# Relation layer of a graph kernel: two loops over the edges become one, and ScalarE takes half of the weighted rows

## The chip, the cores and the metric

One core of one Trainium2 chip. The metric is the device time of one execution in microseconds (us); the kernel before took 2720.02 us (median of 3 runs, 2719.59 to 2724.94).

## The reference

Four graph layers work on 3125 nodes with 128 features and 53125 edges sorted by destination (about 17 for each node). Only the fourth, the relation layer, matters here. In short:

```
h        = relu(layernorm(x))
H[r]     = h @ W[r]                                  # 4 relations, 4 heads of 32
e        = leaky(a_src[type, src] + a_dst[type, dst], 0.2)   # per edge and head
top      = segment_max(e, dst)
p        = exp(e - top[dst])
out      = segment_sum(p * H[type, src], dst) / segment_sum(p, dst)
x        = x + layernorm(h + bias + out)
```

The maximum and the sums are taken for each destination, relation and head, so four sums and 16 denominators are kept for each node; the node step divides and adds them.

## The kernel before

Edges lie in 416 tiles of 128 (one edge for each partition). A step takes G = 8 tiles (1024 edges), so a sweep has M = 52 steps. Each engine runs its own in-order program; `passes_loop` gives each a list of stages with a lag: in tick t an engine does stage (lag, f) for step t - lag, in the order of the list. Semaphores join the engines; `done(step)`, `free(step)` and `prev_done(step)` are the counts for "this step's", "the step two back" and "the step one back". Tiles named two-fold are double buffers.

Because edges are sorted, two tiles in a row (a pair) touch a window of V = 24 nodes (3 groups of 8) at most, and four tiles (a quad) a window of QV = 36. A one-hot of the node in the window turns look-ups and segment sums into matmuls.

The relation layer makes two sweeps:

- `relation_scores`. SP loads the indices, the windows of destination scores (`win`) and the rows of relative node numbers. GpSimd gathers 8 x 128 rows of 132 floats from `h_table` (L651, `gather_rows`), and SP spills them to memory in order. TensorE looks up the destination term (L1824, 24 small matmuls into `ps_q`), VectorE adds and applies the slope (L1892 to L1900), splits the score into three bf16 parts (L1907 to L1913) and marks what does not match (L1886). TensorE turns the tags (L1832, 8 transposes), ScalarE copies them out of PSUM (L1806), and TensorE spreads them (L1841, six matmuls of 512 columns): row (node, type, head), column edge, with -1e30 added where the edge is not of that row. VectorE takes the maxima (L1919, two reduces of 1536) and updates `top` (L1927). After the sweep `top` goes to `top_table` (L1942 to L1951).
- `relation_edges` reads the spilled rows in order, looks up the maxima (L2040), makes exp(e - top) (L2081 to L2029), the one-hots (L2075, L2077) on VectorE, the weights by type (`placed`, L2013) and the weighted rows (`msg`, L2007) on GpSimd, and sums with fp32 matmuls: `placed` (L2050) and `msg` (L2055, 96 columns). VectorE adds the sums to `z` and `acc4` (L2095, L2098), four windows for each step.

`relation_nodes` follows and is not touched. In `relation_scores` the PE program has the stages `[(2, spread_tags), (0, look_up), (1, turn_tags)]`.

Of the kernel before, what the change touches and what calls it, by code (L numbers as in the profile page):

```python
# [25 lines left out]
P = 128  # L26
N = 3125
NB = -(-N // P)
# [3 lines left out]
G = 8  # L32
# [32 lines left out]
LC = RH + 1  # L65
BIG = 1e30
# [72 lines left out]
def prepare(nc, d, r):  # L139

    with Memory(nc) as mem:
# [6 lines left out]
        type_row = mem.sb("type_row", [QN, 4 * P], I16)  # L148
        pair_f = mem.sb("pair_f", [QN, 2, 2])
# [12 lines left out]
        count = mem.sb("count", [P, 3])  # L162
        dst_f = mem.sb("dst_f", [P, T])
# [16 lines left out]
        def _(sp):  # L180
# [9 lines left out]
            sp.dma_start(d["ed_table"][NP:NX, :], zero[:, :].bitcast(BF16)[:, 0:PARTS * LC]).then_inc(stored, 16)  # L190
# [9 lines left out]
            sp.dma_start(d["type_row"].rearrange("(a e) -> a e", e=4 * P), type_row[:, :]).then_inc(stored, 16)  # L200
            sp.wait_ge(key_done, 1)
            sp.dma_start(d["key"], key_i[:, :]).then_inc(stored, 16)
            sp.wait_ge(stored, 128)
# [11 lines left out]
        def _(dve):  # L215
            link = chain(dve, order)
            dve.memset(r.eps[:, :], EPS)
            link(dve.memset(zero[:, :], 0.0))
# [16 lines left out]
            link(last)  # L235
            dve.sem_inc(rel_made, 1)
# [32 lines left out]
            link(dve.tensor_scalar(count[:, 2:3], count[:, 1:2], 1.5, 1.0, ALU.is_gt, ALU.add))  # L269
# [1400 lines left out]
def relation_select(dve, r, values, picked, m, step, sem_done, sem_sum, tmp):  # L1670

    hot = r.type_hot[:, bass.ds(m * G, G), :]
    dve.tensor_tensor(tmp[:, :, :, :], values.rearrange("p g (r h) -> p g h r", r=R),
                      hot.unsqueeze(2).to_broadcast([P, G, H3, R]), ALU.mult).then_inc(sem_done, 1)
    dve.wait_ge(sem_done, done(step))
    dve.tensor_reduce(picked[:, :, :], tmp[:, :, :, :], AX.X, ALU.add).then_inc(sem_sum, 1)
    dve.wait_ge(sem_sum, done(step))

def load_groups(nc, engine, kind, r, m, u0, count):  # L1680

    _, groups = nc.values_load_multi_w_load_instructions(r.pair_group[0:1, bass.ds(m * HALF + u0, count)],
                                                         engines=[kind], min_val=0, max_val=NG - 1)
    return groups

def relation_scores(nc, d, r):

    with Memory(nc) as mem:  # L1690
        idx = mem.two("idx", [P, G], I32)
        type_f, typed = mem.sb("type_f", [P, T]), mem.sem("typed")
        rows = mem.two("rows", [P, G, ROW])
        rel_row = mem.two("rel_row", [V, G * P], I16)
        mixed = mem.two("mixed", [MIX, G * P], I16)
        hot_t = mem.two("hot_t", [V, G * P], BF16)
        win = mem.two("win", [V, HALF, PARTS * LC], BF16)
        tmp = mem.sb("tmp", [P, G, H3, R])
        picked, total, slope, gated, rest = (mem.sb(n, [P, G, H3]) for n in ("picked", "total", "slope", "gated", "rest"))
# [5 lines left out]
        look_rung = mem.sb("look_rung", [V, 1])  # L1705
        best = mem.two("best", [P, GW, G // 2])
        top = mem.two("top", [P, GX])
        top_rows, top_rest = mem.sb("top_rows", [P, 4, P]), mem.sb("top_rest", [P, 4, P])
        top_parts = mem.sb("top_parts", [P, 4, GN, PARTS, LC], BF16)
        ps_q = mem.ps("ps_q")  # L1710
        look = ps_q[:, 0:G * LC].rearrange("p (g c) -> p g c", g=G)
        ps_b = mem.ps("ps_b", [TAG, G * P], BF16)
        ps_m = [mem.ps(f"ps_m{n}", [P, GW * CHUNK]) for n in range(2)]
# [4 lines left out]
        rows_in, reset_done = [mem.sem(f"rows_in{k}") for k in range(2)], mem.sem("rows_reset_done")  # L1718
        spill_out = [mem.sem(f"spill_out{k}") for k in range(2)]
        (hot_t_done, look_done, mis_done, mul_done, pick_done, add_done, slope_done, gate_done, e_done, split_done, tag_done, tag_turn_done,  # L1720
         tag_copy_done, spread_done, best_done, part_done, spill_done) = map(
            mem.sem, ("hot_t_done", "look_done", "mis_done", "mul_done", "pick_done", "add_done", "slope_done", "gate_done", "e_done", "split_done",
                      "tag_done", "tag_turn_done", "tag_copy_done", "spread_done", "best_done", "part_done", "spill_done"))
        (ticket, moved, cleared, made, top_ready, top_turned, top_copied, top_split, stored, pass_ticket, rung_back) = map(
            mem.sem, ("ticket", "moved", "cleared", "made", "top_ready", "top_turned", "top_copied", "top_split", "stored", "pass_ticket", "rung_back"))
# [3 lines left out]
        def _(sp):  # L1729
            def load(m, k, pair, step, q):  # L1730
                if isinstance(m, int):
                    sp.wait_ge(add_done, free(step))
                else:
                    sp.wait_ge(rows_in[k], rows_count(m - 2, k))
                sp.dma_start(idx[k][:, :], d["key"][:, bass.ds(m * G, G)]).then_inc(idx_in[k], 16)
                sp.wait_ge(hot_t_done, free(step))
                sp.dma_start(rel_row[k][:, :], d["rel_row"][bass.ds(m * (G * P), G * P)].partition_broadcast(V)).then_inc(rel_in[k], 16)
                groups = load_groups(nc, sp, mybir.EngineType.SP, r, m, 0, HALF)
                sp.wait_ge(look_done, free(step))
                for u in range(HALF):  # L1740
                    base = sp.snap(((groups[u] + q * GW) * GN) % NP)
                    sp.dma_start(win[k][:, u, :], d["ed_table"][bass.ds(base, V), :]).then_inc(win_in[k], 16)
# [111 lines left out]
        def _(dve):  # L1854
# [74 lines left out]
            def first_maxima(m, k, pair, step, q):  # L1929
                half_maxima(m, k, step, q, 0)  # L1930
# [507 lines left out]
```

## Time and profile before

| | |
|---|---|
| median of 3 runs | 2720.02 us |
| profiled execution, time / span | 2731.82 us / 2730.1 us |
| prepare and the first three layers | 0 to 1757 us of the span |
| `relation_scores` | about 1757 to 2330 us |
| `relation_edges` | about 2330 to 2642 us |
| `relation_nodes` and the end | 2642 to 2730 us |
| busy over the span | PE 70%, DVE 64%, POOL 54%, ACT 35% |

### The profile page before, as it was taken

The numbers are of one execution on the slowest core, as the hardware profiler recorded it, in microseconds if no ns is written. First come the engines' busy times: TensorE is split into PE (matmuls) and PEld (weight loads), VectorE is DVE, ScalarE is ACT, GpSimd is POOL, SyncE is SP. The second block draws the span as 40 slices with busy tenths as digits, with TensorE's granted clock in tenths as the row PEclk, the third lists the DMA queues.
The fourth block names the chain that finished last, engine by engine and source line by source line (L and its number), as shares of the span: only waits on it lengthen the run. The fifth ranks groups of instructions, "written<-read, shape, count | busy, mean of one in ns | idle before, by whom it ended". The sixth has DMA issues, their size and how long they took to land. (4 is left out here: it accounts for less than half of the span.)

```text
span 2730.1 us, 48707 instructions
## 1 busy us (share of the span) xinstructions
PE 1908.9 (70%) x12117; PEld 1345.8 (49%) x12117; DVE 1737.2 (64%) x4374; ACT 968.0 (35%) x1867; POOL 1480.0 (54%) x1442
## 2 busy tenths in 40 slices
PE   3899999987467676656599996444444444499973
PEld 1788878774345454434355654212222221499861
DVE  5777777775666666666743323356666666367668
ACT  2665655643633333332576674201011010111110
POOL 2777777755377777776301000177777775444442
PEclk9555565555755556665799998755555555555555
DMA  4343334325121121111756561544344343233310
GB/s 136 117 116 112 115 112 115 112 86 180 57 57 56 56 56 55 56 55 46 267 184 187 174 216 54 114 114 120 116 115 119 115 117 97 69 114 111 109 64 24
DMA packets 194259, 293.02 MB, mean 107 GB/s; under 512 B 83623, under 2 KB 133154, under 8 KB 193942
## 3 DMA queue, kind: packets, MB, share of 16 engines
q1 hardware_dynamic: 147606, 182.31, 21.4%
q0 software_dynamic: 46592, 109.98, 14.7%
q8 instruction: 28, 0.46, 0.1%
q14 instruction: 33, 0.27, 0.0%
HBM read 224.20 MB, written 67.93 MB: 107 GB/s over the span
## 5 line engine op out<-in xcount | busy, mean ns | idle before, releaser
L651 POOL DMA_INDIRECT rows<-row_table,idx x416 | 411.4, 989 | 170.5 <-issue 131.9
L651 POOL DMA_INDIRECT rows<-h_table,idx x416 | 401.6, 965 | 135.8 <-issue 130.4
L651 POOL DMA_INDIRECT kv<-kv_table,idx x416 | 398.9, 959 | 136.0 <-issue 135.6
L764 PE MATMUL ps_a<-key_hot,low_hot 128*128 128x396 bf16 (+1 forms) x832 | 327.2, 575 | 142.3 <-DVE grid L773 142.1
L1625 PE MATMUL ps<-t,counts 128*128 128x384 bf16 x1875 | 310.4, 330 | 25.9 <-DVE t L1638 19.6
L1602 ACT ACTIVATE counts<-raw,scale 128x2560 bf16<-128x2560 uint8 (+1 forms) x105 | 228.6, 2196 | 95.4 <-PE ps L1625 91.0
L764 PEld LDWEIGHTS ps_a<-key_hot,low_hot 128*128 128x128 bf16 x832 | 107.9, 141 | 308.1 <-DVE grid L773 160.3
L1625 PEld LDWEIGHTS ps<-t,counts 128*128 128x128 bf16 x1875 | 184.2, 98 | 152.6 <-ACT counts L1602 18.8
L750 ACT ACTIVATE apart<-iota_lo,lows 128x128 f32<-128x128 f32 x832 | 254.4, 388 | 3.4
L740 DVE TENSOR_SCALAR key_hot<-iota,keys 128x396 bf16<-128x396 int16 (+1 forms) x832 | 244.3, 364 | 12.9
L1806 ACT ACTIVATE tagged_t<-ps_b 12x1024 bf16<-12x1024 bf16 x52 | 52.7, 1014 | 516.7 <-PE ps_b L1832 516.7
L754 ACT ACTIVATE low_hot<-apart 128x1024 bf16<-128x1024 f32 x104 | 109.9, 1057 | 337.2 <-PE ps_a L764 335.1
L1841 PE MATMUL ps_m<-tagged_t,spread 76*128 76x512 bf16 x312 | 151.7, 625 | 103.6 <-ACT tagged_t L1806 66.1
L2055 PE MATMUL ps_s<-typed,msg 128*128 128x96 f32 x832 | 194.0, 428 | 13.7 <-POOL msg L2007 13.7
L942 PE MATMUL ps_q<-q_win,hot_t 36*128 36x128 f32 x832 | 176.9, 395 | 20.9 <-ACT hot_t L920 13.4
L2055 PEld LDWEIGHTS ps_s<-typed,msg 128*128 128x128 f32 x832 | 181.4, 331 | 18.9 <-POOL msg L2007 17.3
L1919 DVE TENSOR_REDUCE best<-ps_m 128x6 f32<-128x1536 f32 x104 | 181.7, 1747 | 0.1
L942 PEld LDWEIGHTS ps_q<-q_win,hot_t 36*128 36x128 f32 x832 | 161.7, 295 | 26.9 <-issue 18.7
L952 PEld LDWEIGHTS ps_s<-hot,msg 128*128 128x128 f32 x832 | 169.7, 301 | 9.2 <-issue 9.2
L1824 PE MATMUL ps_q<-win,hot_t 24*128 24x17 bf16 x1248 | 41.9, 172 | 187.4 <-DVE gated L1896 154.3
L1393 DVE TENSOR_TENSOR pre<-rows,ps_e 128x1024 f32<-128x1024 f32 x52 | 63.5, 1222 | 161.2 <-DMA rows<-row_table,idx 156.2
L1659 DVE TENSOR_REDUCE total<-ps 128x512 f32<-128x1536 f32 (+1 forms) x21 | 33.3, 1587 | 201.5 <-PE ps L1625 201.5
(355 smaller groups left out, 3224.7 us busy)
## 6 DMA issues: line engine op xcount, KB each, us to landing
raw<-a_bytes SPq DMA_DIRECT2D x90, 640.0 KB, 4.1
spill<-rows SPq DMA_DIRECT2D x52, 528.0 KB, 2.7
rows<-spill SPq DMA_DIRECT2D x52, 528.0 KB, 3.7
a_bytes<-grid SPq DMA_DIRECT2D x6, 1792.0 KB, 15.2
a_bytes<-grid SPq DMA_DIRECT2D x6, 1408.0 KB, 13.2
kv<-kv_table,idx POOLq DMA_INDIRECT x416
rows<-row_table,idx POOLq DMA_INDIRECT x416, 2.5
rows<-h_table,idx POOLq DMA_INDIRECT x416
```

The source lines that it names most:

```text
L651: pool.indirect_dma_start(rows[:, j, :], None, table, bass.IndirectOffsetOnAxis(idx[:, j:j + 1], 0)).then_inc(rows_in, 16)
L740: last = dve.tensor_scalar(a.key_hot[k][u][:, j, :], r.iota16[:, 0:a.width], a.keys[k][:, u * QE + j:u * QE + j + 1], None, ALU.is_equal)
L750: last = act.activation(a.apart[:, j * P:(j + 1) * P], r.iota_lo[:, :], ACT.Square, bias=a.lows[k][:, j:j + 1])
L754: act.activation(a.low_hot[k][:, :], a.apart[:, :], ACT.Relu, bias=1.0, scale=-1.0).then_inc(a.low_done, 1)
L764: last = pe.matmul(a.ps[u][:, 0:a.width], a.low_hot[k][:, (u * QE + j) * P:(u * QE + j + 1) * P], a.key_hot[k][u][:, j, :], start=j == 0, ...
L942: last = pe.matmul(ps_q[:, j * P:(j + 1) * P], hot_t[k][:, j * P:(j + 1) * P], q_win[k][:, j // QE, :], start=True, stop=True)
L952: pe.matmul(ps_s[k][:, u * QV:(u + 1) * QV], msg[k][:, j, :], hot[k][:, j, :], start=j % QE == 0, stop=j % QE == QE - 1)
L1602: act.activation(counts[i][:, :, 0:width * P], plane, ACT.Copy, scale=scale[:, :]).then_inc(cast_done, 1)
L1625: last = pe.matmul(to[:, j * CHUNK:j * CHUNK + PARTS * P], counts[i][:, s_, j * P:(j + 1) * P], t[apply % 2][:, i * RING + s_, :], start=i ...
L1841: last = pe.matmul(ps_m[half][:, g * CHUNK:(g + 1) * CHUNK], spread[:, g, :], tagged_t[k][:, half * CHUNK:(half + 1) * CHUNK], start=True, ...
L1919: dve.tensor_reduce(best[k][:, :, half * 2:half * 2 + 2], ps_m[half][:, :].rearrange("p (g u e) -> p g u e", g=GW, u=2), AX.X, ALU.max).th ...
L2055: last = pe.matmul(ps_s[k][:, u * R * V:(u + 1) * R * V], msg[k][:, j, :], typed[k][:, j, :], start=j % 2 == 0, stop=j % 2 == 1)
```

## The change

`relation_scores` and `relation_edges` become one function, `relation_sweep`, on a new `sweep_loop` whose body holds four ticks, with four slots (SLOTS) for the gathered rows. The spill, the second reading of the rows and `top_table` are gone. The maximum of a step's windows is complete once the next step has been seen, so the tail of the work follows three and four ticks behind. Each tick now has, by engine and in this order:

```
DVE  top_starts(2) first_maxima(2) messages(4) turned_hot(0) tall_starts(3) last_maxima(2)
     make_tall(3) scores(1) sum_starts(4) split(1) mismatch(1) make_hot(3) gaps(3) accumulate(4)
ACT  messages(4) members(2) typed_hot(3) copy_tags(1) exps(3)
PE   spread_first(2) spread_last(2) sums(4) find(3) look_up(0) turn_tags(1)
POOL gather(0)
SP   load(0)
```

The number is the lag. What is new or different: the look-up's one-hot has 96 rows (node and type), so that the destination term comes selected; the maxima are taken in six units of 512 columns, and PSUM has a ring of four banks for them; ScalarE turns each unit into a bf16 one-hot (`members`); `make_tall` splits `top` in three parts and `find` fetches it with 24 matmuls; the sums use the window of 36 nodes, so a `msg` matmul has 144 columns in place of 96 and there are two windows for each step in place of four; `typed_hot` is made on ScalarE; and the weighted rows are made for four of the eight tiles by one VectorE product and for the other four by 16 scaled copies on ScalarE. `acc4` and `z` are cleared by ScalarE ahead of the sweep. `prepare` makes one more row of data (`typed_row`) and a check whether a node's edges reach too far; if they do, or if more than one pass is needed, the sweep runs three times.

```diff
+SLOTS = 4
+SPAN = 1 << 12
+UNITS = 2 * GW
...
+            macro = pair_rf[:, :, :].rearrange("p (m u) k -> p k m u", u=HALF)
+            dve.tensor_reduce(first[:, :], macro[:, 0, :, :], AX.X, ALU.min)
+            link(dve.tensor_reduce(last_group[:, :], macro[:, 1, :, :], AX.X, ALU.max))
+            dve.tensor_tensor(late[:, 0:M - 2], last_group[:, 0:M - 2], first[:, 2:M], ALU.is_ge)
+            link(dve.tensor_tensor(late[:, M - 2:2 * M - 5], last_group[:, 0:M - 3], first[:, 3:M], ALU.is_ge))
+            dve.tensor_scalar(count[:, 2:3], count[:, 1:2], 1.5, None, ALU.is_gt)
+            link(dve.tensor_reduce(again[:, :], late[:, :], AX.X, ALU.max))
+            link(dve.tensor_tensor(again[:, :], again[:, :], count[:, 2:3], ALU.max))
+            link(dve.tensor_scalar(count[:, 2:3], again[:, :], 2.0, 1.0, ALU.mult, ALU.add))
...
+                for u in range(HALF):
+                    sp.dma_start(win[k][:, u, :], d["ed_table"][bass.ds(bases[u], V), :].rearrange("v (r c) -> (v r) c", r=R)).then_inc(win_in[k], 16)
...
+            def gather(m, s, pair, step, q, c):
+                k = s % 2
                 pool.wait_ge(idx_in[k], pair * 16 + 16)
+                pool.wait_ge(msg_done, step + 1)
+                pool.wait_ge(rest_done, step + 1)
+                gather_rows(pool, rows[s], d["h_table"], idx[k], rows_in[s], ticket)
...
+            def members(m, s, pair, step, q, c):
+                act.wait_ge(find_done, free(step))
+                for i in range(UNITS):
+                    half, g = divmod(i, GW)
+                    act.wait_ge(best_done, step * UNITS + (i + 5))
+                    act.activation(member[s % 2][:, g, half * CHUNK:(half + 1) * CHUNK], ps_m[(s * UNITS + i) % 4][:, :], ACT.Relu,
+                                   bias=1.0, scale=10.0 / BIG).then_inc(member_done, 1)
...
+            def typed_hot(m, s, pair, step, q, c):
...
+                for j in range(G):
+                    last = act.activation(apart[:, j, :], typed_window, ACT.Square, bias=shift[k][:, j:j + 1])
+                last.then_inc(apart_done, 1)
+                act.wait_ge(apart_done, done(step))
+                act.wait_ge(seg_done, free(step))
+                act.activation(typed[k][:, :, :], apart[:, :, :], ACT.Relu, bias=1.0, scale=-1.0).then_inc(typed_done, 1)
...
+            def exps(m, s, pair, step, q, c):
+                k = s % 2
+                act.wait_ge(gap_done, step + (SLOTS + 1))
+                act.activation(fall[k][:, :, :], gap[k][:, :, :], ACT.Relu).then_inc(fall_done, 1)
...
+                act.activation(power[k][:, :, :], fall[k][:, :, :], ACT.Exp, scale=-1.0).then_inc(exp_done, 1)
...
+            def messages(m, s, pair, step, q, c):
+                k = s % 2
+                act.wait_ge(exp_done, done(step))
+                act.wait_ge(seg_done, free(step))
+                for j in range(QE, G):
+                    for h in range(H3):
+                        part = slice(h * (P // H3), (h + 1) * (P // H3))
+                        last = act.activation(msg[k][:, j, part], rows[s][:, j, part], ACT.Copy, scale=power[k][:, j, h:h + 1])
+                last.then_inc(rest_done, 1)
...
+            def spread_units(s, step, units):
+                for i in units:
+                    half, g = divmod(i, GW)
+                    pe.wait_ge(member_done, step * UNITS + (i + 1))
+                    pe.matmul(ps_m[(s * UNITS + i) % 4][:, :], spread[:, g, :], tagged_t[s % 2][:, half * CHUNK:(half + 1) * CHUNK],
+                              start=True, stop=True).then_inc(spread_done, 1)
...
+            def spread_first(m, s, pair, step, q, c):
+                pe.wait_ge(tag_copy_done, done(step))
+                pe.wait_ge(mis_done, done(step))
+                spread_units(s, step, range(4))
+
+            def spread_last(m, s, pair, step, q, c):
+                spread_units(s, step, range(4, UNITS))
+
+            def find(m, s, pair, step, q, c):
+                k = s % 2
+                pe.wait_ge(tall_done, done(step))
+                pe.wait_ge(member_done, step * UNITS + (UNITS + 4))
+                ahead = min(2, M - 1 - m) if isinstance(m, int) else 2
+                pe.wait_ge(own_done, step + (ahead + 3))
+                for j in range(G):
                     for g in range(GW):
...
+                        last = pe.matmul(found[:, j, :], member[k][:, g, j * P:(j + 1) * P],
+                                         tall_parts[k][:, (j // 2) * GW + g, :, :].rearrange("p n h -> p (n h)"), start=g == 0, stop=g == GW - 1)
+                last.then_inc(find_done, 1)
+
+            def sums(m, s, pair, step, q, c):
+                k = s % 2
+                pe.wait_ge(place_done, done(step))
+                pe.wait_ge(hot_done, done(step))
+                pe.wait_ge(sum_added, step * 2 + 3)
...
+                pe.wait_ge(msg_done, step + (SLOTS + 1))
+                pe.wait_ge(rest_done, step + (SLOTS + 1))
+                pe.wait_ge(typed_done, done(step))
...
+                    last = pe.matmul(ps_s[k][:, u * R * QV:(u + 1) * R * QV], msg[k][:, j, :], typed[k][:, j, :], start=j % QE == 0, stop=j % QE == QE - 1)
+                last.then_inc(seg_done, 1)
+            sweep_loop(pe, r, ((look_done, 2), (tag_turn_done, 2), (spread_done, 2 * UNITS), (find_done, 2), (seg_done, 2)),
+                       [(2, spread_first), (2, spread_last), (4, sums), (3, find), (0, look_up), (1, turn_tags)])
...
+            def gaps(m, s, pair, step, q, c):
+                k = s % 2
+                dve.wait_ge(find_done, done(step))
+                if not isinstance(m, int) or m + 3 < M:
+                    dve.wait_ge(look_done, step + 6)
+                dve.tensor_reduce(peak[:, :, :], found.rearrange("p g (n h) -> p g h n", h=H3), AX.X, ALU.add).then_inc(peak_done, 1)
...
+                dve.tensor_tensor(gap[k][:, :, :], known, score[s][:, :, :], ALU.subtract).then_inc(gap_done, 1)
```

## Rows read from the trace of the kernel before

**Rows 1.** Busy time of each engine in two stretches of the relation layer.
```profile
core 0: us, PE busy (x) PEld busy (x) DVE busy (x) ACT busy (x) POOL busy (x), PEclk, DMA share, GB/s
1757.00:2330.00 573.00, 250.32 (x1980) 111.10 (x1980) 377.26 (x960) 53.47 (x56) 410.28 (x429) 0.50 0.38 110
2330.00:2642.00 312.00, 269.80 (x2912) 254.10 (x2912) 197.88 (x684) 38.54 (x157) 132.68 (x107) 0.50 0.32 100
```

**Rows 2.** Groups by line: busy us, mean ns, idle before.
```profile
L651 POOL DMA_INDIRECT rows<-h_table,idx x416 | 401.6, 965 | 135.8 <-issue 130.4 <-DMA idx<-key 5.4
...
L1886 DVE TENSOR_SCALAR tagged_t<-mixed,rung 28x1024 bf16<-28x1024 int16 x52 | 24.9, 478 | 3.2
...
L1919 DVE TENSOR_REDUCE best<-ps_m 128x6 f32<-128x1536 f32 x104 | 181.7, 1747 | 0.1
```

**Rows 3.** Timeline of `relation_scores`: start, us, engine, line, [idle before].
```profile
1783.63 0.18 DVE L1907 TENSOR_SCALAR tagged<-e 128x32 bf16<-128x32 f32 x1
...
1784.35 0.19 DVE L1913 TENSOR_TENSOR tagged<-rest,tagged 128x32 bf16<-128x32 f32 x1
...
1794.88 1.07 PE L1832 MATMUL ps_b<-ident,tagged 128*76 128x128 bf16 x8 [0.65 <-DVE tagged L1913]
...
1796.07 1.01 ACT L1806 ACTIVATE tagged_t<-ps_b 12x1024 bf16<-12x1024 bf16 x1 [9.27 <-PE ps_b L1832]
...
1797.22 1.46 PE L1841 MATMUL ps_m<-tagged_t,spread 76*128 76x512 bf16 x3 [1.28 <-ACT tagged_t L1806]
...
1799.64 0.39 DVE L1927 TENSOR_TENSOR top<-top,best 128x3 f32 x2 [0.24 <-DVE best L1919]
```

**Rows 4.** Timeline of `relation_edges` on PE and ACT.
```profile
2450.10 0.80 PE L2040 MATMUL ps_q<-win,hot_t 24*128 24x17 bf16 x24
...
2450.83 0.82 PE L2050 MATMUL ps_s<-hot,placed 128*16 128x24 f32 x16
...
2453.87 0.23 ACT L2025 ACTIVATE fall<-gap 128x32 f32<-128x32 f32 x1 [4.04 <-DVE gap L2086]
...
2454.13 0.23 ACT L2029 ACTIVATE power<-fall 128x32 f32<-128x32 f32 x1
...
2460.96 0.80 PE L2040 MATMUL ps_q<-win,hot_t 24*128 24x17 bf16 x24
```

**Rows 5.** Timeline of the attention layer on PE and ACT, same clock.
```profile
310.62 3.47 PE L952 MATMUL ps_s<-hot,msg 128*128 128x36 f32 x16
314.02 1.13 PE L955 MATMUL ps_s<-hot,weight 128*9 128x36 f32 x16
315.08 3.78 PE L942 MATMUL ps_q<-q_win,hot_t 36*128 36x128 f32 x16
318.79 2.82 PE L764 MATMUL ps_a<-key_hot,low_hot 128*128 128x396 bf16 x8
...
303.96 2.45 ACT L750 ACTIVATE apart<-iota_lo,lows 128x128 f32<-128x128 f32 x8
306.44 1.06 ACT L754 ACTIVATE low_hot<-apart 128x1024 bf16<-128x1024 f32 x1
307.59 1.15 ACT L917 ACTIVATE apart<-quad_row,neg_rung 36x1024 f32<-36x1024 int16 x1
```

**Rows 6.** Groups by line of the nearest shapes elsewhere.
```profile
L867 DVE TENSOR_TENSOR hot<-const,rel 128x288 f32<-128x288 f32 x52 | 23.4, 451 | 0.0
...
L2311 ACT ACTIVATE out<-ps 128x512 f32<-128x512 f32 x25 | 14.9, 597 | 23.2 <-PE ps_a L2305 23.2
...
L1213 DVE TENSOR_TENSOR x_nodes<-x_nodes,c 128x512 f32<-128x512 f32 x6 | 4.2, 692 | 0.2
```

**Rows 7.** Timeline: first scores of `relation_scores`, first of `relation_edges`, its last sum.
```profile
1782.73 0.19 DVE L1892 TENSOR_TENSOR total<-rows,picked 128x32 f32<-128x32 f32 x1 [4.70 <-DMA rows<-h_table,idx]
...
2345.73 0.38 ACT L2021 ACTIVATE terms<-e 128x32 f32<-128x32 f32 x2 [13.34 <-DVEq L611]
...
2641.49 0.26 DVE L2098 TENSOR_TENSOR acc<-acc,ps_s 128x96 f32 x1
```

More of the change, by code:

```diff
@@ L1680, in load_groups, with load_starts @@
[L1680 to L1687, printed above, removed]
+def load_starts(nc, kind, table, m, u0, count, most):
+    _, starts = nc.values_load_multi_w_load_instructions(table[0:1, bass.ds(m * HALF + u0, count)], engines=[kind], min_val=0, max_val=most)
+    return starts
@@ L1807, in _ @@
[L1807 to L1811 removed]
+                act.wait_ge(spread_done, step * UNITS + UNITS)
+                act.activation(tagged_t[s % 2][TAG0:TAG, :], ps_b[TAG0:TAG, :], ACT.Copy).then_inc(tag_copy_done, 1)
@@ L1902, in split @@
-            def split(m, k, pair, step, q):
-                e = r.e[:, bass.ds(m * G, G), :]
+                own = r.e[:, bass.ds(m * G, G), :]
+                dve.tensor_tensor(own, own, look[:, :, :], ALU.add).then_inc(own_done, 1)
+                dve.wait_ge(own_done, done(step))
+                dve.wait_ge(rows_in[s], slot_count(m, s))
+                dve.tensor_tensor(total[:, :, :], rows[s][:, :, P:ROW], own, ALU.add).then_inc(add_done, 1)
+                dve.wait_ge(add_done, done(step))
@@ new lines, in accumulate @@
+            def accumulate(m, s, pair, step, q, c):
+                k = s % 2
+                if isinstance(m, int) and m == 0:
+                    dve.wait_ge(wiped, c * 2 + 2)
+                dve.wait_ge(seg_done, done(step))
+                for u in range(2):
+                    z = r.z[0:RH, bass.ds(starts_of[4][u], QV)]
+                    dve.wait_ge(z_added, step * 2 + (u + 1))
+                    dve.tensor_tensor(z, z, ps_s[k][0:RH, (2 * R + u) * QV:(2 * R + u + 1) * QV], ALU.add).then_inc(z_added, 1)
+                    a = r.acc4[:, :, bass.ds(starts_of[4][u], QV)]
+                    dve.wait_ge(sum_added, step * 2 + (u + 5))
+                    dve.tensor_tensor(a, a, ps_s[k][:, u * R * QV:(u + 1) * R * QV].rearrange("p (r w) -> p r w", r=R), ALU.add).then_inc(sum_added, 1)
@@ L2114, in relation_nodes @@
+            sweep_loop(dve, r, [(semaphore, 2) for semaphore in two] + [(msg_done, SLOTS), (gap_done, SLOTS)],
+                       [(2, top_starts), (2, first_maxima), (4, messages), (0, turned_hot), (3, tall_starts), (2, last_maxima), (3, make_tall), (1, scores), (4, sum_starts),
+                        (1, split), (1, mismatch), (3, make_hot), (3, gaps), (4, accumulate)], next_pass, next_cycle)
 def relation_nodes(nc, d, r, out, rows, load):
```

592 lines of the change are left out of this document (289 added, 303 removed).

## The prediction

> **What bounds the kernel now.** I read the stage table first, then the groups by line, then the timelines. The relation layer's two sweeps take 573 and 312 us [rows 1]. In the first no engine computes all the time: DVE is busy for 377 of 573 us. What sets its pace is GpSimd's gather: 416 gathers at 401.6 us busy and 135.8 us of gaps, mostly "issue", make 537 us, 10.3 us for each of 52 steps [rows 2]. The second sweep is TensorE's: 270 busy of 312 us, and from one look-up to the one two steps on 10.86 us pass, 5.4 us a step [rows 1, 4]. Both sweeps run at a clock of 0.50 (1.2 GHz), the second although PE is busy nearly throughout [rows 1]. The end of the span is a plain sequence of stages, so what the sweeps lose or gain the kernel does.
>
> **What goes.** 312 us of the second sweep, with its look-ups, row reads and about 16 us before its first activation [rows 7]. GpSimd's share stays 10.3 us a tick, a floor of 52 x 10.3 = 537 us. If only that counted, 350 us would be won. It does not: what the second sweep did now lies in the same tick, in fixed order.
>
> **TensorE's work in a tick.** Spread: six units of 512 columns; three take 1.46 us, 0.43 each, 2.6 in all [rows 3]. Sums of `placed`, 36 columns: 16 fp32 instructions like the attention layer's, 1.06 us from one start to the next group's [rows 5]. Sums of `msg`, 144 columns, no row: 36 columns take 3.40 us for 16 (the load is the limit), 128 columns 3.71 us, 0.232 each [rows 5]. From the latter in proportion to the columns 0.26 each, 4.2 us; the lower bound is the 3.7 itself, the upper 4.2 plus the 3.4 of loads that no longer hide, 7.6. I take 4.2, since loads do hide behind longer matmuls in those rows. Look-up: 24 matmuls, 0.73 us to the next group [rows 4]; 12 columns for 17 and 96 rows for 24. `find`: 24 with 128 rows and 12 columns. Turn: 1.07 us [rows 3]. For `find` I take the look-up's 0.73 us too; the upper bound is the pitch of the turns, whose load is 128 rows by 76 columns, 0.11 us each, so 24 x 0.11 = 2.6 us [rows 3]. I choose 0.73 since the shape loaded, 128 columns of bf16, is the look-up's but for its rows. The sum is 2.6 + 1.06 + 4.2 + 0.73 + 0.73 + 1.07 = 10.4 us, no more than GpSimd's.
>
> The Trainium skill ("TensorE: Matmul & The Clock Gate", section "LDWEIGHTS (loading the stationary operand)") says that a weight load's time goes by its columns and that the number of rows does not matter. By it `find` costs what the look-up does; were it to go by rows, the tick would be 3 us longer, the fourth rival. No row here has a 128-row bf16 load of 128 columns in front of so short a matmul, so the trace does not settle it.
>
> **ScalarE's work in a tick.** One scaled copy of 32 elements with its factor from memory is in no row. Eight activations of 128 elements with a bias from memory take 2.45 us, 0.306 each [rows 5]; 1024 elements take 1.06 us and 32 take 0.23, 0.83 ns an element [rows 4, 5], so 96 fewer save 0.08: 0.226 each. Lower bound 0.15, the pitch of two activations of 32 elements without that operand (0.38 for two less the 0.23 of one) [rows 7]; upper 0.32, one alone (0.23) plus what a bias from memory adds (1.15 against 1.06) [rows 4, 5]. I take 0.226: sixteen in order 3.7 us. Members: six of 512 columns from PSUM, 0.60 alone [rows 6], 0.52 in a row. `typed_hot`: 8 x 0.32 + 1.2 + 0.2 = 4.0. Tag copy 1.01 [rows 3], exps 0.5 [rows 4]. Sum 3.7 + 3.2 + 4.0 + 1.0 + 0.5 = 12.4 us.
>
> **VectorE's work in a tick.** Six reduces of 512: 1.75 us for 1536 [rows 2] is about 0.15 plus 1.04 ns an element, 0.68, 0.65 in order: 3.9. Four updates of `top` in two pairs, each after a gap of about 0.24: 1.3 [rows 3]. Half of the weighted rows 0.69 [rows 6] and `placed`, with a gap, 1.1 together. `make_hot` 0.42 [rows 6]. `split`, four dependent operations from 1783.63 to 1784.54, 0.9 [rows 3]. By that pitch of 0.22: scores 0.65, `make_tall` 1.6, `gaps` 0.9. The two 1024-column marks (`turned_hot`, `mismatch`) 0.41 to 0.45 each in order, 0.48 alone [rows 2]. Accumulate, two windows, 1.15. Sum 12.8 us.
>
> All three lie above GpSimd's 10.3 us, and they wait for one another.
>
> **The chain through a tick.** PE's order ends with `turn_tags` and begins with `spread_first`, which needs the tag copy in between; and `spread_last` (units 4 and 5) stands ahead of `sums`. Unit 4 needs a bank back, so ScalarE must have made member 0, and ScalarE's order puts `messages` first, which need the weights of `exps`, which follow the tag copy. So, from the end of the tag copy:
>
> exps 0.55; sixteen copies 3.7; members 0 and 1, 1.1; to PE 0.14 and unit 5, 0.43; sums 1.06 + 4.2; find and look-up 1.46; turns 1.07; to ScalarE and back with the tag copy 0.12 + 1.01 + 0.14. That is 15.0 us. PE stands about 3.1 us before unit 4 in every tick, from its unit 3 (1.7 us after its start) to 4.9 us. The copies' other side is hidden: if VectorE did all eight tiles, it would pay 0.6 us more there, and the chain 3.7 less.
>
> VectorE alongside: first reduce 0.6 us after PE's start, through `first_maxima` 3.2, messages 4.3, turned 4.7, `last_maxima` (waits for unit 5, which comes at 6.0) 7.5, `make_tall` 9.1, own score 9.5; PE is ready for `find` at 11.1. `gaps` wait for the look-up until 12.8 and end at 13.7, accumulate ends at 14.8. So VectorE has 1.6 us to spare ahead of `find` and 0.8 at the end. The gather of four steps ahead starts when the copies end, 4.3 us into the tick, and lands about 1 us into the next, 8 us early: GpSimd, its queue and SP's window loads are hidden as long as a tick is over 10.3 us. Smaller window packets and the wider one-hot row lie there too.
>
> To the 15.0 I add 0.2 for the loop's turn: in the second sweep the chained PE work of 5.2 us took 5.4 [rows 4]. A tick is 15.2 us.
>
> **The sum.** The first scores come 26 us into the stage (1782.7 less 1757) [rows 7], the next three wait for gathers; with VectorE's 9.5 us ahead of the scores in a tick, tick 4 starts at 49 us. Ticks 4 to 51 are full: 48 x 15.2 = 730. Ticks 52 to 55 lack the early stages: 14.5 + 12.8 + 11 + 10.5 = 49. The layer's sweep is 828 us against 885 (573 + 312). ScalarE's clearing of `acc4` (about 11 us for 13312 elements at 0.83 ns) hides in the first 26 us. `prepare` gets eight small chained operations at about 0.22, 2 us, on its path; its extra product and transfer are hidden behind its loads. Net -57 + 2 = -55 us: the profiled execution goes from 2731.8 (span 2730.1) to 2677, and the median, which lies 11.8 lower, from 2720 to **2665 us**. Break-even is a tick of about 16.3 us.
>
> **Rivals.**
> - Scaled copies do not overlap (0.32 each, 5.1 us in a tick; the slower side). Tick 16.6, sweep 49 + 797 + 54 = 900, with prepare +17: 2737 us. For it: the operand from memory; against it: the eight squares in order. It decides from about 0.30 a copy on.
> - VectorE is the bound. Its ten register loads a tick and its waits have no row; if they cost 0.2 us each where nothing hides them, own score comes at 11.1 and its spare time is gone; at 0.35 each the tick is 16.3 to 16.8, 2715 to 2745 us. Against it: before, the four loads of a step left only gaps of 0.24 [rows 3].
> - The clock rises to 2.4 GHz, or the copies take 0.15 each. PE's 10.4 us halve in the first case, VectorE's 12.8 stay: tick 13.2, 2665 - 51 x 2.0 = 2563 us; in the second tick 14.0, 2604. Against the clock: 0.50 at nearly full busy time.
> - Weight loads go by rows: `find` 2.6 us and the 96-row look-up 1.9, +3.0 us a tick: 2665 + 51 x 3.0 = 2818 us. Against: the shape loaded has as many columns as the look-up's.
> - The change doesn't do what it says: the sweep runs three times, some 4300 us. The 416 gathers show one pass [rows 2], and two steps apart lie about 60 nodes, so 1 in 100.
>
> **How the numbers follow.** My case (tick 14.6 to 15.9, own range 2634 to 2700) 0.50; VectorE 0.16; copies 0.12; clock or fast copies 0.12; loads by rows 0.07; others, such as several queues late together, 0.03. Faster by over 0.2% (0.2% is about what a measurement here can tell) 0.66, from my case, the fast one and a quarter of VectorE's; within 0.2%, 0.07, from VectorE's and the copies' edges; slower 0.27. The range takes in the fast-copy case, and above the copies' and VectorE's: 2595 to 2760.
>
> **What would show it.** A repeat of about 15.2 us between unit 0s; ScalarE with sixteen copies in about 3.7 us, just ahead of the members; PE idle for about 3 us before unit 4, released by ScalarE's member, and 1.3 us before unit 0, released by the tag copy; no wait of VectorE for rows; `find` in 0.7 us; `msg` sums in 4.2 us; PEclk 0.50. Wrong would be: a wait of PE for `tall` or own score before `find` (VectorE bound), a wait of VectorE for gathered rows, or a clock above 0.5.

## The result and the profile after

The changed kernel takes 2743.41 us (median of 4 runs, 2736.25 to 2744.58) against 2721.46 us (2719.59 to 2724.94) for the kernel before: a ratio of 1.0071, 95% interval 1.0053 to 1.009. It is slower by 22 us, and it was forecast to be 55 us faster. The profiled execution took 2743.47 us, with a span of 2741.6.

The stage table places it. The layer's sweep runs from about 1736 to 2653 us of the span, 917 us, where the two sweeps of before took 573 and 312 [rows 1]. The stages ahead of it ended some 21 us earlier in this profile than in that of before, although nothing in them but `prepare` was changed (this profiled execution of before, 2731.82 us, lay itself 10 us above the kernel's median); so the profile shows +32 us for the sweep and the medians +22 for the kernel.

The windows of the kernel after: the whole sweep, and two stretches of 2 us in a tick that begins at 2181.00.
```profile
core 0: us, PE busy (x) PEld busy (x) DVE busy (x) ACT busy (x) POOL busy (x), PEclk, DMA share, GB/s
1736.00:2653.00 917.00, 520.01 (x4888) 371.10 (x4888) 570.42 (x1970) 650.07 (x1823) 409.45 (x431) 0.60 0.20 47
...
2189.00:2191.00 2.00, 2.00 (x10) 2.00 (x9) 1.30 (x8) 1.97 (x7) 1.39 (x3) 0.50 0.23 37
2191.00:2193.00 2.00, 1.69 (x47) 1.47 (x46) 1.17 (x7) 1.89 (x7) 1.54 (x2) 0.97 0.30 68
```
No engine is busy throughout: ScalarE leads with 650 of 917 us, 71%, and VectorE, busy for 62%, looks harmless. The clock is no longer 0.50 all through but 0.60: after PE had been busy for all of 2189 to 2191 at 0.50 (1.2 GHz) it stood at 0.97, close to 2.4 GHz, from 2191 to 2193.

The length of a tick, read on ScalarE's `fall`, once in each tick, in a timeline of the kernel after:
```profile
2148.45 0.23 ACT L1921 ACTIVATE fall<-gap 128x32 f32<-128x32 f32 x1
2164.64 0.23 ACT L1921 ACTIVATE fall<-gap 128x32 f32<-128x32 f32 x1
2180.88 0.23 ACT L1921 ACTIVATE fall<-gap 128x32 f32<-128x32 f32 x1
2196.78 0.23 ACT L1921 ACTIVATE fall<-gap 128x32 f32<-128x32 f32 x1
2216.28 0.23 ACT L1921 ACTIVATE fall<-gap 128x32 f32<-128x32 f32 x1
```
Three ticks of about 16.1 us and one of 19.5, in which the loop turns. Of the 48 full ticks of the trace the 37 plain ones take 16.03 us on average and the 11 with a jump back to the start of the body 19.50, 16.8 together, where 15.2 was forecast and 16.3 was break-even. 48 full ticks at 1.6 us more are 78 of the 89 us by which the sweep (917) exceeds its forecast (828).

The tick that begins at 2181.00, on PE and ACT:
```profile
2181.00 1.89 PE L1973 MATMUL ps_m<-tagged_t,spread 76*128 76x512 bf16 x4 [1.27 <-ACT tagged_t L1896]
2181.48 3.50 ACT L1935 ACTIVATE msg<-rows,power 128x32 f32<-128x32 f32 x16
2185.00 1.57 ACT L1903 ACTIVATE member<-ps_m 128x512 bf16<-128x512 f32 x3
2185.65 1.09 PE L1973 MATMUL ps_m<-tagged_t,spread 76*128 76x512 bf16 x2 [2.77 <-ACT member L1903]
2186.68 1.14 PE L2003 MATMUL ps_s<-hot,placed 128*16 128x36 f32 x16
2187.75 3.86 PE L2010 MATMUL ps_s<-typed,msg 128*128 128x144 f32 x16
2191.93 0.76 PE L1992 MATMUL ps_q<-tall_parts,member 128*128 128x12 bf16 x24 [0.31 <-DVE e L2068]
2192.55 0.74 PE L1958 MATMUL ps_q<-win,hot_t 96*128 96x4 bf16 x24
2194.56 1.07 PE L1966 MATMUL ps_b<-ident,tagged 128*76 128x128 bf16 x8 [1.27 <-DVE tagged L2088]
```
Nearly every step of the forecast chain is there at its forecast size: sixteen copies in 3.50 us, PE idle for 2.77 us ahead of unit 4, unit 4 at 4.65. But two waits stand in it that the chain did not have: PE waits for VectorE's own score (L2068) ahead of `find`, and for its split (L2088) ahead of the turns.

So VectorE, in a timeline of the same kernel, from the end of one tick to the end of the next; its counterpart of before is [rows 3]:
```profile
2180.66 0.30 DVE L2179 TENSOR_TENSOR acc<-acc,ps_s 128x144 f32 x1
2182.49 1.89 DVE L2097 TENSOR_REDUCE best<-ps_m 128x2 f32<-128x512 f32 x3 [1.52 <-PE ps_m L1973]
...
2184.60 0.46 DVE L2103 TENSOR_TENSOR top<-top,best 128x3 f32 x2 [0.23 <-DVE best L2097]
...
2186.01 0.48 DVE L2057 TENSOR_SCALAR hot_t<-typed_row,look_rung 96x1024 bf16<-96x1024 int16 x1
2187.41 1.89 DVE L2097 TENSOR_REDUCE best<-ps_m 128x2 f32<-128x512 f32 x3 [0.92 <-PE ps_m L1973]
...
2191.68 0.19 DVE L2068 TENSOR_TENSOR e<-e,ps_q 128x32 f32 x1
...
2193.58 0.18 DVE L2082 TENSOR_SCALAR tagged<-score 128x32 bf16<-128x32 f32 x1 [1.14 <-issue]
...
2196.64 0.31 DVE L2179 TENSOR_TENSOR acc<-acc,ps_s 128x144 f32 x1
2201.42 1.89 DVE L2097 TENSOR_REDUCE best<-ps_m 128x2 f32<-128x512 f32 x3 [4.47 <-issue]
```
Three holes of 1.52, 0.92 and 1.14 us stand exactly where `top_starts`, `tall_starts` and `sum_starts` load registers, and one of 4.47 where the loop turns. The second says "PE" and in the tick before "issue" (0.76); the first says "PE", though unit 0 was through by then: its releaser is the event that came last by the profile, not what the engine did. From the end of one tick to the end of the next 15.98 us pass (2180.66 to 2196.64); without the three holes, 3.58 us, VectorE has 12.4 us of its own work, and it has no time to spare. What VectorE's queue did there is in the rows of two source lines of the same kernel (duration in ns, minimum/median/maximum):
```profile
L1688 DVEq FUSED_REGOPS  x464: 64/183/211, 1770.0 to 2631.8; - x155
...
L1688 DVEq TENSOR_LOAD <-top_base x104: 339/344/366, 1769.6 to 2630.6; - x104
...
L2113 DVEq TENSOR_LOAD <-quad_base x52: 526/532/542, 1806.1 to 2640.3; - x52
```
With a further 0.02 for each value (a check of its bounds), one group of four values costs 0.34 + 4 x (0.18 + 0.02) = 1.2 us, and the group of two 0.53 + 2 x (0.19 + 0.02) = 0.95 us: 3.3 us a tick for ten values, where the holes are 3.58. These are not counted as busy time, so no busy share shows them.

### The profile page after: what moved, and what is told of

Its sections match the earlier page's. It is cut to its first block and busy times, and to the rows that moved or that the text cites. A ratio compares the mean times of both kernels' runs of the same rounds, so it can differ in the third digit from the quotient of the medians.

```text
span 2741.6 us, 49607 instructions
## 1 busy us (share of the span) xinstructions
PE 1859.0 (68%) x12113; PEld 1303.5 (48%) x12113; DVE 1729.8 (63%) x4707; ACT 1526.1 (56%) x3477; POOL 1330.5 (49%) x1337
## 5 line engine op out<-in xcount | busy, mean ns | idle before, releaser
L667 POOL DMA_INDIRECT rows<-row_table,idx x416 | 399.9, 961 | 170.1 <-issue 131.7
L2097 DVE TENSOR_REDUCE best<-ps_m 128x2 f32<-128x512 f32 x312 | 196.1, 683 | 158.5 <-PE ps_m L1973 86.2
L1903 ACT ACTIVATE member<-ps_m 128x512 bf16<-128x512 f32 x312 | 177.8, 597 | 121.4 <-DVE best L2097 120.3
L2010 PE MATMUL ps_s<-typed,msg 128*128 128x144 f32 x832 | 190.9, 413 | 4.2 <-issue 4.2
L1973 PEld LDWEIGHTS ps_m<-tagged_t,spread 76*128 76x128 bf16 x312 | 37.3, 120 | 324.8 <-ACT member L1903 223.0
L1935 ACT ACTIVATE msg<-rows,power 128x32 f32<-128x32 f32 x832 | 181.9, 307 | 8.4 <-ACT power L1926 4.0
L958 PE MATMUL ps_q<-q_win,hot_t 36*128 36x128 f32 x832 | 163.7, 373 | 19.2 <-ACT hot_t L936 13.1
L968 PEld LDWEIGHTS ps_s<-hot,msg 128*128 128x128 f32 x832 | 157.4, 280 | 9.2 <-issue 9.2
L958 PEld LDWEIGHTS ps_q<-q_win,hot_t 36*128 36x128 f32 x832 | 148.7, 273 | 24.6 <-issue 18.9
## 6 DMA issues: line engine op xcount, KB each, us to landing
a_bytes<-grid SPq DMA_DIRECT2D x6, 1408.0 KB, 13.4
```

What stands on the lines that cost most here:

```text
L667: pool.indirect_dma_start(rows[:, j, :], None, table, bass.IndirectOffsetOnAxis(idx[:, j:j + 1], 0)).then_inc(rows_in, 16)
L958: last = pe.matmul(ps_q[:, j * P:(j + 1) * P], hot_t[k][:, j * P:(j + 1) * P], q_win[k][:, j // QE, :], start=True, stop=True)
L1903: act.activation(member[s % 2][:, g, half * CHUNK:(half + 1) * CHUNK], ps_m[(s * UNITS + i) % 4][:, :], ACT.Relu, bias=1.0, scale=10.0 / B ...
L1935: last = act.activation(msg[k][:, j, part], rows[s][:, j, part], ACT.Copy, scale=power[k][:, j, h:h + 1])
L1973: pe.matmul(ps_m[(s * UNITS + i) % 4][:, :], spread[:, g, :], tagged_t[s % 2][:, half * CHUNK:(half + 1) * CHUNK], start=True, stop=True). ...
L2010: last = pe.matmul(ps_s[k][:, u * R * QV:(u + 1) * R * QV], msg[k][:, j, :], typed[k][:, j, :], start=j % QE == 0, stop=j % QE == QE - 1)
```

## The experiments

All kernels start from the changed kernel (2743 us); the kernel before stood at 2722.24, 2726.88 and 2722.49 us in the three series. Ratios are to the kernel before of the same series; differences to the changed kernel go across series and are good to some 5 us.

**Where the loads stand.** First: all three groups at the start of the tick.
```diff
-[(2, top_starts), (2, first_maxima), ..., (3, tall_starts), (2, last_maxima), ..., (4, sum_starts), ...]
+[(2, top_starts), (3, tall_starts), (4, sum_starts), (2, first_maxima), ...]
```

> All three groups of register loads of VectorE stand at the start of its tick, ahead of first_maxima, where it waits about 1.5 us for unit 0 anyway. Theory Q (VectorE's own queue sets the pace: the loads ahead of last_maxima cost about 0.9 us and those ahead of split about 1.1 us in every tick): the tick falls by 1 to 2 us, the time from 2743 to between 2640 and 2690 us. Theory C (the chain of the prediction: tag copy, sixteen copies on ScalarE, unit 5, sums, find): VectorE has room before find, so no more than 10 us change.

Second: `sum_starts` alone moved behind `gaps`.
```diff
-... (1, scores), (4, sum_starts), (1, split), (1, mismatch), (3, make_hot), (3, gaps), (4, accumulate)]
+... (1, scores), (1, split), (1, mismatch), (3, make_hot), (3, gaps), (4, sum_starts), (4, accumulate)]
```

> Only the two register loads of accumulate move, from before split to before accumulate. Theory Q: split, turn_tags and the tag copy come 1.1 us earlier and the loads fall where VectorE then waits for unit 0: about 50 us less, 2690 us. Theory C: turn_tags starts when find and look_up end and not when split ends, so less than 10 us change.

Measured: 2782.02 us, 1.022 (1.0192 to 1.0247) and 2751.14 us, 1.0101 (1.0083 to 1.0118). Neither brought a gain, and the first cost 39 us. Timelines of VectorE, first the kernel with all loads at the start:
```profile
2161.02 0.30 DVE L2179 TENSOR_TENSOR acc<-acc,ps_s 128x144 f32 x1
2166.00 1.89 DVE L2097 TENSOR_REDUCE best<-ps_m 128x2 f32<-128x512 f32 x3 [4.67 <-issue]
```
And the kernel with `sum_starts` behind `gaps`:
```profile
2169.87 0.19 DVE L2151 TENSOR_TENSOR gap<-peak,score 128x32 f32<-128x32 f32 x1
2171.34 0.18 DVE L2176 TENSOR_TENSOR z<-z,ps_s 16x36 f32 x1 [1.27 <-issue]
...
2173.79 1.89 DVE L2097 TENSOR_REDUCE best<-ps_m 128x2 f32<-128x512 f32 x3 [1.52 <-issue]
```
The loads keep their length wherever they go, and where only short operations stand ahead of them they are all idle time. I had expected that the wait for PE at the start of a tick would hide them. It is too short: one hole of 4.67 us took the place of 1.52 + 0.92 + 1.14 = 3.58. The three plain ticks between two turns have holes of 4.67, 4.59 and 4.25 us there, 4.5 on average; the changed kernel's three have 3.5 in all. That is 1.0 us a tick or some 46 us in 48, against 39 measured. Where VectorE never waits for another engine, moving its loads among its short operations gains nothing.

**The turn of the loop.** Eight ticks in the body in place of four, so the engines go through the body six times in place of twelve and jump back six times less.
```diff
+BODY = 8
-    head = -(-reach // SLOTS) * SLOTS
+    head = M % BODY
-            with engine.Fori(head // SLOTS, M // SLOTS) as i:
-                for k in range(SLOTS):
+            with engine.Fori(0, (M - head) // BODY) as i:
+                for k in range(head, head + BODY):
```

> The loop body holds eight ticks in place of four, so there are 6 turns of the loop in place of 12. Theory T (each turn back costs VectorE about 3.4 us before its first reduce, since its queue starts anew): 6 x 3.4 = 20 us less, about 2723 us. Rival (the cost goes with the number of instructions that must be fetched, not with the turn): no change, 2743 us.

Measured: 2724.10 us, 1.0001 (0.999 to 1.0012), 19 us less than the changed kernel, 3.2 us for each turn that is gone. Fewer turns are worth nearly the 3.4 us that lie between a tick with a turn and one without, so these are a cost of the turn.

**The copies.** VectorE makes all eight tiles of `msg`, ScalarE none.
```diff
-                for j in range(QE, G):
-                    for h in range(H3):
-                        ...
-                last.then_inc(rest_done, 1)
+                act.sem_inc(rest_done, 1)
-                dve.tensor_tensor(msg[k][:, 0:QE, :]...
+                dve.tensor_tensor(msg[k][:, 0:G, :]...
```

> All eight tiles' weighted rows are made by VectorE, no scaled copies on ScalarE. Theory C: PE's 2.8 us before unit 4 go and nothing takes their place, so 2743 - 52 x 2.8 = about 2600 us. Theory Q: VectorE gets 0.5 to 0.65 us more in every tick and gains at most what it waits for unit 5; 2743 to 2780 us.

Measured: 2737.79 us, 1.0059 (1.004 to 1.0078). Its interval and that of the changed kernel overlap: where the chain would have given some 140 us, the copies are worth nothing that can be told. The waits of this kernel, from 1850 to 2600 us:
```profile
ACT member L1903 <- DVE best L2093: 257.4, 88, 5.3
...
PE ps_m L1969 <- ACT member L1903: 86.9, 44, 4.4
...
DVE best L2093 <- issue: 60.0, 44, 4.7
...
DVE tagged L2078 <- issue: 51.6, 45, 1.2
```
PE still waits 87 us for the member (138 in the changed kernel), now because ScalarE has to wait for VectorE's maxima, 257 us (107 in the changed kernel), and VectorE's own "issue" has stayed. That VectorE's 0.53 us of extra product cost nothing either has its reason in a timeline of this kernel:
```profile
2114.63 1.22 DVE L2160 TENSOR_TENSOR msg<-rows,power 128x1024 f32<-128x1024 f32 x1
...
2116.64 1.89 DVE L2093 TENSOR_REDUCE best<-ps_m 128x2 f32<-128x512 f32 x3 [0.40 <-issue]
```
The product stands ahead of `tall_starts`, and the hole of these loads is 0.40 us where it was 0.92: more of their time lies behind the longer product.

**Without loads.** The three groups are replaced by constants, so that the maxima and sums go to fixed places and not to each step's nodes. Once with ScalarE's copies, once with all of `msg` on VectorE.
```diff
-                starts_of[2] = load_starts(nc, mybir.EngineType.DVE, top_base, m, 0, HALF, GX - GW)
+                starts_of[2] = [GW * u for u in range(HALF)]
-                starts_of[3] = load_starts(nc, mybir.EngineType.DVE, top_base, m, 0, HALF, GX - GW)
+                starts_of[3] = [GW * u for u in range(HALF)]
...
+                starts_of[4] = [0, QV]
```

> VectorE's three groups of register loads are left out: top, tall and the sums use fixed places in place of the loaded ones, so the output is not the reference's; every other instruction stays. Theory Q (VectorE's queue sets the pace: 12.7 us of work and 3.5 us of register loads in a tick): the tick falls from 16.2 until the chain of copies on ScalarE and sums on TensorE holds it, which its measured terms make 14.7 us: 52 x 1.5 = 78 us less, about 2665 us. Rival (the gaps marked issue are a wait for something else): no change.

> As f1, the register loads left out and the output therefore not the reference's, and all weighted rows on VectorE. If two limits stand behind each other (VectorE's queue, then ScalarE's copies in the chain), taking both away leaves VectorE's 12.7 + 0.6 = 13.3 us: 52 x 2.9 = 150 us less than the changed kernel, about 2595 us, 70 less than f1, while the same step alone (e3) gave 6. Rival (the copies cost nothing in the chain): about f1's time plus 30 us.

Measured: 2587.84 us, 0.9488 (0.9473 to 0.9504) and 2572.92 us, 0.9435 (0.9419 to 0.9451). The first is 155 us less than the changed kernel: 2.7 us in a plain tick (16.0 to 13.4), and 4.8 in one with a turn (19.5 to 14.7), since VectorE has time of its own for part of the turn now. On average that is 3.2 us a tick, close to the 3.3 of the queue rows, but it is not their price. The edit takes more from VectorE than the loads, because places that are constants also shorten the operations that use them, and once VectorE no longer sets the pace another chain does. A timeline of the first, one tick on PE, and VectorE's updates of `top` in it:
```profile
2096.79 1.03 PE L1973 MATMUL ps_m<-tagged_t,spread 76*128 76x512 bf16 x4 [1.27 <-ACT tagged_t L1896]
...
2099.22 0.36 DVE L2103 TENSOR_TENSOR top<-top,best 128x3 f32<-128x3 f32 x2
...
2101.46 1.10 PE L1973 MATMUL ps_m<-tagged_t,spread 76*128 76x512 bf16 x2 [3.63 <-ACT member L1903]
2102.48 1.14 PE L2003 MATMUL ps_s<-hot,placed 128*16 128x36 f32 x16
2103.55 3.66 PE L2010 MATMUL ps_s<-typed,msg 128*128 128x144 f32 x16
...
2110.15 1.88 PE L1973 MATMUL ps_m<-tagged_t,spread 76*128 76x512 bf16 x4 [1.27 <-ACT tagged_t L1896]
```
The updates take 0.36 us where they took 0.46; with all such operations VectorE's own work is 11.8 us (13.35 from one tick's end to the next less 1.55 of waits for PE), 0.6 less than in the changed kernel. What is left is the chain of the forecast, bare: PE waits only for the member and the tag copy. It takes 13.36 us, not 15.0, and I had expected only half of the gain. 1.4 of the 1.6 us are PE's own: the sums take 4.57 us (5.26 forecast), `find` and look-up 1.21 (1.46), the turns 0.62 (1.07). The windows show the clock at 0.50 through most of the sums and at 1.00 for `find` and the look-up.
```profile
2103.00:2105.00 2.00, 2.00 (x17) 1.90 (x15) 1.57 (x10) 1.97 (x6) 0.64 (x1) 0.50 0.23 38
...
2107.00:2109.00 2.00, 1.88 (x58) 1.69 (x56) 1.46 (x6) 0.98 (x2) 1.70 (x2) 1.00 0.38 78
```
Without the copies a tick without a turn falls to 12.7 us, and the kernel to only 15 us less, where 70 were expected. VectorE works nearly throughout again: in the tick that starts at 2101.02 it runs from the first reduce to the end of the split, 10.0 us, with one hole of 0.27, and waits 0.69 us for unit 0, which has to come back over turns and tag copy. A tick with a turn takes 15 to 16.6 us here, so the turn costs its 3 us again.

**Loads used twice.** `tall_starts` of a tick loads the values that `top_starts` loaded a tick earlier; here, with a body of eight, they stay in registers.
```diff
+                loaded_in[r.place["n"]] = starts_of[2]
-                starts_of[3] = load_starts(nc, mybir.EngineType.DVE, top_base, m, 0, HALF, GX - GW)
+                starts_of[3] = loaded_in.get(r.place["n"] - 1) or load_starts(nc, mybir.EngineType.DVE, top_base, m, 0, HALF, GX - GW)
```

> Body of eight ticks, and make_tall takes the places that top_starts loaded for the same step one tick earlier (a fresh load only in the first tick of a body); all results are the reference's. Theory Q: 7/8 of a group of four loads goes, about 0.8 us exposed, so 35 us on top of e2's 19: about 2690 us. Rival (loads are hidden and only their place matters, as e1 and e4 gained nothing): 2724 us.

Measured: 2695.47 us, 0.9884 (0.9867 to 0.99): 48 us under the changed kernel, 29 of them beyond the longer body. That is below the kernel before. A plain tick takes 15.15 us, 0.9 less; the first tick of a body, which holds the turn and loads afresh, takes 21.2 where it took 19.7 with the longer body alone.

**All products on GpSimd.** `placed` and all of `msg` ahead of the gathers in GpSimd's program, neither on VectorE nor on ScalarE.
```diff
-            sweep_loop(pool, r, (), [(0, gather)], reset)
+            sweep_loop(pool, r, ((msg_done, SLOTS), (place_done, 2)), [(4, messages), (0, gather)], reset)
```

> placed and the weighted rows of all eight tiles are made by GpSimd ahead of its gather, as in the kernel before; no scaled copies, nothing of it on VectorE. Theory Q: VectorE loses about 0.95 us of work in each tick, the chain 3.5 us: 50 to 60 us less, about 2690 us. Rival: GpSimd's 2.3 us ahead of the gather make it 12.6 us a tick, still below 15, so they cost nothing; if they did, the time would stay at 2740.

Measured: 2730.62 us, 1.0017 (1.0007 to 1.0026), 13 us less where 50 to 60 were expected: about 1 us of VectorE's busy time taken away from each tick is worth a quarter of that. The product had stood ahead of `tall_starts`, and without it the hole of these loads grows: in the three plain ticks between two turns it is 1.12, 1.50 and 0.95 us, where it was 0.57, 0.75 and 0.92. One of them:
```profile
2163.16 1.89 DVE L2103 TENSOR_REDUCE best<-ps_m 128x2 f32<-128x512 f32 x3 [1.50 <-issue]
```

**Loads behind long operations.** Body of eight, values kept; the two pairs of `top` values loaded behind the first reduce of each half, and `sum_starts` behind `make_hot`.
```diff
                                       AX.X, ALU.max).then_inc(best_done, 1)
+                    if g == 0:
+                        halves = load_starts(nc, mybir.EngineType.DVE, top_base, m, 2 * half, 2, GX - GW)
+                        loaded_in[r.place["n"], half] = halves
...
-... (1, scores), (4, sum_starts), (1, split), (1, mismatch), (3, make_hot), (3, gaps), (4, accumulate)]
+... (1, scores), (1, split), (1, mismatch), (3, make_hot), (4, sum_starts), (3, gaps), (4, accumulate)]
```

> The work is divided as in the changed kernel, ScalarE's sixteen copies included, with a body of eight ticks; the loads of top are issued two at a time right behind the first reduce of each half, make_tall reuses them one tick later, and the two loads of the sums stand behind make_hot, where VectorE still works on two long operations. Results are the reference's. Theory Q: loads behind long operations are hidden, so the tick comes near that of f1 (no loads), about 13.5 us plus 0.7 for the turns: 2600 to 2640 us. Rival (a load costs its time wherever it stands): as f3, about 2695 us.

Measured: 2643.66 us, 0.9716 (0.97 to 0.9732), 100 us less than the changed kernel and 52 less than the kernel with values used twice, from which it differs in where the loads stand (and in that the four of `top` come as two pairs). A plain tick takes 14.0 us. VectorE in its timeline:
```profile
2000.54 0.69 DVE L2107 TENSOR_REDUCE best<-ps_m 128x2 f32<-128x512 f32 x1 [0.28 <-PE ps_m L1983]
2001.88 1.29 DVE L2107 TENSOR_REDUCE best<-ps_m 128x2 f32<-128x512 f32 x2 [0.65 <-issue]
...
2005.20 1.97 DVE L2107 TENSOR_REDUCE best<-ps_m 128x2 f32<-128x512 f32 x3
...
2012.61 0.26 DVE L2159 TENSOR_REDUCE peak<-ps_q 128x32 f32<-128x96 f32 x1 [0.72 <-issue]
```
1.4 us of holes are left of 3.6; the loads of the second half don't show at all. On this base the copies were tried again, and two bodies, and the split with GpSimd.

All of `msg` on VectorE (the edit of before on the new base), and the same with 24 ticks in the body:

> As h2_hidden, all weighted rows on VectorE. Theory Q with the copies' chain as second limit: between f2 and h2, about 15 us below h2. If what remains of the loads keeps VectorE the limit, it is 0 to 30 us above h2.

> As h1_hidden_all_dve with a body of 24 ticks, 2 turns of the loop in place of 6. If a turn costs VectorE 5 us whatever the body's length, 4 x 5 = 20 us less than h1; if the cost goes with the instructions to be fetched, the same as h1.

Measured: 2653.35 us, 0.9754 (0.9733 to 0.9775) and 2636.56 us, 0.968 (0.966 to 0.9699). ScalarE's copies, worth nothing before, are worth 10 us here, and four turns less are worth 17 us, 4.2 us each. These turns carry more than those of the changed kernel, since the first tick of a body loads afresh: it takes 20.4 us in the first of the two, a plain one 14.5.

And `placed` with half of `msg` on GpSimd, the other half on VectorE, no copies:
```diff
-            sweep_loop(pool, r, (), [(0, gather)], reset)
+            sweep_loop(pool, r, ((rest_done, SLOTS), (place_done, 2)), [(4, messages), (0, gather)], reset)
```

> As h2_hidden, but placed and four tiles' weighted rows on GpSimd ahead of its gather in place of ScalarE's sixteen copies. The chain loses 3.5 us, VectorE 0.3 us, GpSimd comes to 10.3 + 1.4 = 11.7 us: 20 to 40 us below h2, the fastest of all. Rival (GpSimd's products slow VectorE's, or the gather becomes the limit): no faster than h1.

Measured: **2624.29 us**, 0.9645 (0.9621 to 0.967), 19 us below the kernel with ScalarE's copies, the fastest of those that load each step's places, and 97 us under the kernel before. GpSimd's part in its timeline, one product of 0.42 and one of 1.05 us ahead of eight gathers:
```profile
2011.37 0.42 POOL L1884 TENSOR_TENSOR placed<-type_hot,power 128x128 f32<-128x128 f32 x1
2011.74 1.05 POOL L1886 TENSOR_TENSOR msg<-rows,power 128x512 f32<-128x512 f32 x1
...
2015.12 0.98 POOL L669 DMA_INDIRECT rows<-h_table,idx  x1 [2.33 <-DVE msg L2177]
```
The gather's queue waited 2.33 us for its slot in this tick, so the two products cost it nothing, and ScalarE makes the members right behind the maxima.

## Why the prediction was wrong

**The step that failed** is "VectorE has 1.6 us to spare ahead of `find` and 0.8 at the end", which rests on register loads at no cost. The forecast put the price into a rival: at 0.35 us a load "the tick is 16.3 to 16.8, 2715 to 2745 us". By the queue rows the ten loads cost 3.3 us a tick, 0.33 each; VectorE's own score ends 11.0 us after the tag copy, not 9.5, and with 12.4 us of work and 3.58 of holes VectorE fills the plain tick of 16.0 us. The rival had the mechanism; that its time, too, holds the measured 2743 is in part luck, since 0.6 us of the average tick is the loop's turn beyond the forecast's 0.2, which it did not have. The rival got 0.16 on the argument that four loads of a step had left only gaps of 0.24 before [rows 3]. That row was read wrongly: a reduce of 1.75 us [rows 2] stood ahead of them there, longer than a group of loads, so they were hidden, not free; and the gap itself is no price of loads, as the changed kernel has it too (0.23), with no load between the reduce and the update. In the new order they stand behind an update of `acc` (0.31), a mark (0.48) and a slope (0.19).

**The turn of the loop** was a second miss: 0.2 us a tick, from the two-tick body of before [rows 4]; measured, 19.50 less 16.03 in 11 of 48 ticks, 0.8 a tick. The four-tick body is far longer in instructions. With its 0.6 us too little and the plain tick's 1.03 us above the chain's 15.0, the average tick is 16.8. The two instruction queues, q8 and q14, carried 61 packets before and 126 after. The Trainium skill ("Runtime: NRT & Kernel Launch", section "Instruction fetch mechanics") says that a taken branch whose target lies outside the pages at hand has to wait until the target is fetched; the 3.2 us for each turn agree with such a wait, but no run here shows that it is the fetch and not another part of the turn: with eight ticks in the body the queues carried more, 187 packets, and the kernel was 19 us shorter.

**Sizes on the chain** were right one by one and their sum was not the pace. Copies 3.50 us for 16 (3.7 forecast; the rival at 5.1 is out), idle time ahead of unit 4 2.77 (3.1), unit 4 at 4.65 (4.9), ahead of unit 0 1.27 (1.3), `placed` sums 1.07 (1.06), `msg` sums 3.0 to 4.2 (4.2 where the clock stood at 0.50 throughout). The predicted sign "PE idle for about 3 us before unit 4" was in the trace in full, and yet the copies were worth nothing: what PE lost there it would have lost later, waiting for VectorE's split. The wait named as the sign of the other case, own score ahead of `find`, was what told them apart.

**The clock** was forecast at 0.50 and was 0.60; PE's part of the chain is 1.4 us shorter in the kernel without loads, but with VectorE at the limit that gave nothing.

**`find`** costs what the look-up does. Two groups by line of the kernel after, one with loads of 128 rows, one with 96:
```profile
L1958 PEld LDWEIGHTS ps_q<-win,hot_t 96*128 96x128 bf16 x1248 | 35.5, 97 | 44.8 <-issue 44.8
L1992 PEld LDWEIGHTS ps_q<-tall_parts,member 128*128 128x128 bf16 x1248 | 35.3, 97 | 61.9 <-DVE e L2068 61.1 <-issue 0.6
```
Both take 97 ns, and `find` 0.76 us for 24 (0.73 forecast). By the Trainium skill ("TensorE: Matmul & The Clock Gate", section "LDWEIGHTS (loading the stationary operand)"), a load's time goes by its columns and the rows do not matter; the trace agrees.

**Hidden as forecast**: no wait of VectorE for gathered rows stands in the ticks shown. VectorE's own sum was 0.4 us too high (12.8 against 12.4). ScalarE's member took 597 ns, as [rows 6] said.

**What stays open**: why three groups in a row leave holes of 4.25 to 4.67 us where their queue rows add up to 3.3, and how much of the turn is fetching and how much other work of the queue. A body unrolled for the whole sweep was not tried.

## What to carry to other kernels

An engine's queue works too: count register loads (about 0.33 us for each value here) and loop turns with its operations before deciding which engine sets the pace, and read a missing cost in the old trace as "hidden behind what?" rather than as zero. Put loads behind the longest operation of the same engine, keep the values for the tick that needs them again, and lengthen the body. A predicted wait that is found in the trace proves its mechanism, not that removing it would save time; follow the next wait behind it.

## What the runs showed of the hardware

- A group of loads is one TENSOR_LOAD of 0.34 us (four values) or 0.53 us (two values, `quad_base`) and about 0.2 us for each value. Three groups in a row left VectorE idle for 4.25 to 4.67 us, more than the 3.3 us of their queue rows.
- A group of four values left a hole of 0.92 us behind a product of 0.69 us and a mark of 0.48, and one of 0.40 behind a product of 1.22 and the same mark.
- Two updates of `top` took 0.46 us with places from registers and 0.36 with constant places.
- Behind a running reduce of 0.69 us, a group for two values left a hole of 0.65; behind `make_hot` one of 0.72.
- A turn of the loop cost 3.2 us with four ticks against eight in the body, and 4.2 us with eight against 24, there with the fresh loads of a body's first tick.
- A scaled copy of 32 elements takes 307 ns alone, and sixteen in a row 3.50 us, 0.219 each.
